# Linear attention with a routed expert layer: the residual's normalisation moved, late gathers by sequence, the mask of heads on ScalarE

## What was changed

Three things. In routing, ScalarE no longer writes the residual x + xn, and it copies back the centred weights of the step before (`s - 3`) instead of those that TensorE makes in the same step; the residual of all 16 sequences is written during the three sequences of early attention. GpSimd gathers sequences 0 to 3 in pairs as before and every later one by itself, with fewer waits between rounds. In attention, the product of `QB` (sums of keys and values) with the mask of heads, one VectorE instruction per sequence on 128 x 432 elements, becomes one ScalarE activation per head, each on 128 x 27 elements with the head's column of the mask as its scale; with `H = 16` these are sixteen per sequence. They stand after `q_by_row(s)` and ahead of `attention_T(s - 1)` in ScalarE's list.

```diff
--- before.py
+++ after.py
@@ -447,24 +447,24 @@
                             in_=row(s * TPS + t, 0, ROW), in_offset=None,
                         ).then_inc(scattered[g][j % 2], 16)
 
-            for pair_of in range(SEQS // 2):
-                g = pair_of // (GSEQ // 2)
-                if pair_of % (GSEQ // 2) == 0:
+            together = [(0, 1), (2, 3)] + [(s,) for s in range(4, SEQS)]
+            for seqs in together:
+                g = seqs[0] // GSEQ
+                if seqs[0] % GSEQ == 0:
                     for b in range(2):
                         pool.wait_ge(y_stored[b], 16 * (BODIES * (g + 1) + 1))
                     pool.wait_ge(gidx_ready, g + 1)
-                if pair_of == 0:
+                if seqs[0] == 0:
                     for h in range(GROUPS):
                         for u in range(2):
                             pool.wait_ge(scattered[h][u], 16 * TPS * TOPK * GSEQ // 2)
-                if pair_of * 2 < EARLY:
-                    pool.wait_ge(fin_step, min(pair_of * 2 + 2, EARLY))
+                    pool.wait_ge(fin_step, EARLY)
                 for k in range(TOPK):
-                    for u in range(2):
-                        s = pair_of * 2 + u
+                    for s in seqs:
+                        u = s % 2
                         apart = s >= EARLY and k < APART
-                        if pair_of or k:
-                            pool.wait_ge(added[u], 16 * TPS * (pair_of * TOPK + k))
+                        if k and s < EARLY or s > 1 and not k:
+                            pool.wait_ge(added[u], 16 * TPS * (s // 2 * TOPK + k))
                         for t in range(TPS):
                             n = (s * TPS + t) * TOPK + k
                             where = bass.IndirectOffsetOnAxis(ap=gidx[:, n:n + 1], axis=0)
@@ -520,6 +520,8 @@
                     xn_T(s + 1, 1 - u)
                 act.wait_ge(d_ready, s + 1)
                 act.activation(ez[u][:, :, :], ex[u][:, :, :], ACT.Exp).then_inc(exp_ready, 1)
+                if not isinstance(s, int) or s > SLOTS:
+                    centred(s - (SLOTS + 1), GB[1 - u])
                 if after:
                     norm(row_tile(s + 1), s + 1, NBR, RR, E - 1).then_inc(norm_done, 1)
                 act.wait_ge(comb_ready, s + 1)
@@ -527,11 +529,6 @@
                                comb[u][:, :, :], ACT.Copy, scale=1.0 / ALPHA).then_inc(row_ready, 1)
                 act.wait_ge(ct_done, ready(s))
                 act.activation(xc[u][:, L:SK], CTB[u][:, 0:P], ACT.Copy).then_inc(ct_ready, 1)
-                if g or not isinstance(s, int) or s >= SLOTS:
-                    centred(s - SLOTS, GB[u])
-                if after:
-                    act.wait_ge(norm_done, s + 2)
-                    norm(res_tile(s + 1), s + 1, NB, ONER)
 
             act.sem_inc(xnT_ready, SLOTS)
             act.sem_inc(ct_ready, SLOTS)
@@ -554,8 +551,6 @@
                 norm(xn_tile(s), s, NB, RSTD).then_inc(xn_ready, 1)
             xn_T(0, 0)
             norm(row_tile(0), 0, NBR, RR, E - 1).then_inc(norm_done, 1)
-            act.wait_ge(norm_done, 1)
-            norm(res_tile(0), 0, NB, ONER)
             route(step, act.Fori, lambda g: None, second_part)
 
 
@@ -632,8 +627,20 @@
                 act.wait_ge(pr_ready, s * HALVES)
                 act.activation(qrow[:], CB[:, 0:BY_ROW * P], ACT.Copy).then_inc(qrow_ready, 1)
 
+            def own_heads(s, u):
+
+                act.wait_ge(s_done, s + 1)
+                act.wait_ge(red_done, since(s, 1) * REDS)
+                by_head = "p (c h) -> p h c"
+                for h in range(H):
+                    i = act.activation(sm[u].rearrange("p t c -> p (t c)").rearrange(by_head, h=H)[:, h, :],
+                                       QB[:, 0:(TPS - 1) * OV].rearrange(by_head, h=H)[:, h, :], ACT.Copy,
+                                       scale=headones[:, h:h + 1])
+                i.then_inc(sm_ready, 1)
+
             def sequence(s, u, before, more):
                 q_by_row(s)
+                own_heads(s, u)
                 if before:
                     attention_T(s - 1)
                 if more:
@@ -644,11 +651,14 @@
                 features(first, first % 2)
                 for s in range(first, first + count):
                     sequence(s, s % 2, s > first, s < first + count - 1)
+                    for r in range(s * SEQS // EARLY, (s + 1) * SEQS // EARLY):
+                        norm(res_tile(r), r, NB, ONER)
                 attention_T(first + count - 1)
                 act.wait_ge(fin_step, first + count)
 
-            for k in range(SEQS - SLOTS, NE // 2):
-                centred(k, GB[k % 2])
+            for k in range(SEQS - SLOTS - 1, NE // 2):
+                centred(k, GB[(k + SLOTS) % 2])
+            act.wait_ge(norm_done, SEQS)
             early(0, EARLY)
             act.wait_ge(b1_in, 16)
             act.wait_ge(tabs_ready, GROUPS)
@@ -1331,9 +1341,6 @@
                     normalise(s - 1)
                 if parts:
                     add_part(s - 1, 1 - u, 1, second)
-                dve.wait_ge(s_done, s + 1)
-                TT(sm[u][:, :, :], QB[:, 0:(TPS - 1) * OV].rearrange("p (t c) -> p t c", c=OV),
-                   headmask.unsqueeze(1).broadcast_to([P, TPS - 1, OV]), ALU.mult).then_inc(sm_ready, 1)
                 for r in range(HALVES):
                     with_q(s, u, r)
                     if r + 2 < HALVES:
```

## The computation

```python
xn = layernorm(x)                                   # over the 128 features
# linear attention, 16 heads of 8 features, causal
q = (elu(q) + 1) * 8 ** -0.5 ; k = elu(k) + 1       # q, k, v = xn @ W_qkv.T, by heads
num[l] = sum over m <= l of (q[l] . k[m]) v[m] ;  den[l] = sum over m <= l of q[l] . k[m]
attn = (num / max(den, 1e-6)) @ W_out.T
# routed experts: 32 experts, the top 4 of each token
t = xn * rsqrt(mean(xn * xn) + 1e-5) * norm_scale
w, idx = softmax of the top 4 of (t @ gate_w.T + gate_b)
h = swiglu(t @ w1[e].T + b1[e]) ;  ffn = xn + sum over e in idx of w[e] * (h @ w2[e].T + b2[e])
out = x + attn + ffn                                # x + xn is the "residual" of the change
```

## Baseline

| | |
|---|---|
| Time, median of 3 | 839.31 us |
| Profiled execution, its own time | 842.94 us |
| Span of its profile | 841.1 us |
| Granted TensorE clock, mean | 0.966 of full speed |
| VectorE (DVE) busy | 693.0 us, 82% |
| TensorE (PE) busy | 669.5 us, 80% |
| GpSimd (POOL) busy | 589.6 us, 70% |
| ScalarE (ACT) busy | 371.5 us, 44% |
| Chain that ended last, by engine | POOL 38%, PE 24%, issue 14%, DVE 8%, ACT 5% |

### Profiler output for the unedited kernel

One profiled execution on the slowest core, in us unless ns is written; L12 is line 12 of the kernel. 1 busy time (PEld: TensorE's weight loads), 2 busy tenths in 40 slices (PEclk: granted clock), 3 DMA queues, 4 the chain that ended last, 5 costly groups with the idle time before them and its releaser, 6 DMA issues.

```text
span 841.1 us, 18318 instructions
## 1 busy us (share of the span) xinstructions
PE 669.5 (80%) x4346; PEld 549.0 (65%) x4346; DVE 693.0 (82%) x2009; ACT 371.5 (44%) x1035; POOL 589.6 (70%) x516
## 2 busy tenths in 40 slices
PE   0425654658988899999699999979999999989975
PEld 0414433426767899999689899946666676666654
DVE  5886786848875898999489899859999999999965
ACT  2747667631104677777477777731112112221100
POOL 0177777777777777660688888787877878788760
PEclk9999999999996999999799999999999999999987
DMA  8722234355322777775688888642332323223220
GB/s 274 293 94 99 106 116 146 138 172 166 119 85 82 223 235 237 229 233 171 148 207 206 205 211 213 214 107 73 70 72 69 68 75 62 75 69 69 73 32 25
DMA packets 111453, 116.89 MB, mean 139 GB/s; under 512 B 16400, under 2 KB 93168, under 8 KB 111280
## 3 DMA queue, kind: packets, MB, share of 16 engines
q1 hardware_dynamic: 79728, 78.62, 30.2%
q0 software_dynamic: 31680, 37.78, 18.1%
HBM read 59.52 MB, written 56.82 MB: 138 GB/s over the span
## 4 chain that ended last, share of the span: by engine, by line
POOL 38%; PE 24%; issue 14%; DVE 8%; ACT 5%; DMA 5%; SPq 2%; ACTq 1%; DVEq 0%; POOLq 0%
POOL xres L476 18%; POOL W L472 13%; POOL xr L472 7%; PE kvb L697 3%; PE kvb L761 3%; PE bank L761 3%; PE ob L770 3%; DMA xin<-expert_rows 2%; PE kvb L690 2%; ACT xn L490 2%; PE bank L752 2%; DVE es L1273 1%; PE bank L681 1%; DVE es L1280 1%; ACT xres L490 1%
## 5 line engine op out<-in xcount | busy, mean ns | idle before, releaser
L445 POOL DMA_INDIRECT expert_rows<-xr,sidx x256 | 256.7, 1003 | 118.9 <-issue 81.0
L476 POOL DMA_INDIRECT xres<-expert_out,gidx x100 | 160.3, 1603 | 58.8 <-issue 30.2
L472 POOL DMA_INDIRECT W<-expert_out,gidx x96 | 109.5, 1140 | 29.5 <-issue 29.5
L580 ACT ACTIVATE es<-ob,xin 128x128 f32<-128x128 f32 x320 | 99.7, 363 | 66.8 <-PE ob L770 63.4
L824 PE MATMUL bank<-es,cst 128*128 128x512 f32 x192 | 100.9, 621 | 17.4 <-DVE es L1256 17.4
L1202 DVE COPY es<-W 128x384 f32 x320 | 105.8, 371 | 8.1 <-issue 5.4
L761 PE MATMUL kvb<-es 128*128 128x128 f32 x640 | 100.9, 281 | 0.3
L770 PE MATMUL ob<-es 128*128 128x128 f32 x640 | 98.8, 277 | 0.8 <-DVE es L1218 0.8
L761 PE MATMUL bank<-es 128*128 128x128 f32 x640 | 98.9, 278 | 0.0
L1210 DVE TENSOR_SCALAR es<-bank 128x256 f32<-128x256 f32 x160 | 66.9, 418 | 31.9 <-PE bank L761 29.7
L1273 DVE TENSOR_TENSOR es<-bank,es 128x512 f32<-128x512 f32 x128 | 85.9, 680 | 3.5 <-PE bank L824 3.4
(11 more groups left out here) (161 smaller groups left out, 1293.0 us busy)
## 6 DMA issues: line engine op xcount, KB each, us to landing
xin<-expert_rows SPq DMA_DIRECT2D x320, 80.0 KB
expert_out<-es SPq DMA_DIRECT2D x40, 512.0 KB
W<-weights SPq DMA_DIRECT2D x1, 6144.0 KB, 18.7
expert_rows<-zeros SPq DMA_DIRECT2D x66, 80.0 KB, 18.0
spill<-xc SPq DMA_DIRECT2D x16, 320.0 KB, 2.2
expert_rows<-xr,sidx POOLq DMA_INDIRECT x256, 2.3
xc<-spill SPq DMA_DIRECT2D x16, 256.0 KB, 3.1
out<-xres SPq DMA_DIRECT2D x16, 256.0 KB, 3.3
```

Of the source, the lines that this page charges most:

```text
L445: pool.indirect_dma_start(out=xs[g][:, :], out_offset=bass.IndirectOffsetOnAxis(ap=sidx[:, n:n + 1], axis=0), in_=row(s * TPS + t, 0, ROW) ...
L472: pool.indirect_dma_start(out=kept(s, k, s >= GSEQ)[:, t * E:(t + 1) * E], out_offset=None, in_=yd[g][:, :], in_offset=where).then_inc(add ...
L476: pool.indirect_dma_start(out=xres[:, (s * TPS + t) * E:(s * TPS + t + 1) * E], out_offset=None, in_=yd[g][:, :], in_offset=where, compute ...
L580: m = act.activation(yo[q][:, h * E:(h + 1) * E], YB[q % 2][:, h * E:(h + 1) * E], ACT.Copy, scale=xin[q][:, ds(es[h] + (h * ROW + E), 1)])
```

## On the chip

Faster: a run takes 1.7% less time than it did.

The changed kernel takes 825.88 us (median of four runs, 825.31 to 826.97), against 839.66 us before on the same chip (four runs, 837.64 to 842.96). The ratio is 0.9834, 95% interval 0.9800 to 0.9867: 13.8 us less. The profiled execution took 825.31 us, that of before 842.94, so between the two profiles stand 17.6 us; the run that was profiled before lay 3.3 us above its median.

A forecast was written before the change was run, and what follows sets the result against it. The prediction took ScalarE to hold up routing, with VectorE's needs setting the shortened step. Its sum was 839.3 - 22 (routing) + 6 (late attention) - 7 (gather wait) = 816; it predicted 817 us, 8 chances in 10 for 803 to 831.

The forecast's parts named there:

- Routing: Loop per sequence, held up by ScalarE: step falls from 8.8 to about 6.6 us, up to 31 us, taken as 24.
- Early attention: Stage after the routing loop: ScalarE has idle gaps for most of the 64 moved activations; charged 2 us.
- 22 us pass through: Before the second expert group: GpSimd's last scatters end some 25 us before it starts, so 22 us of gain remain.
- The mask: Late attention: sixteen activations, 2.8 us, delay the copy of transposed attention; each sequence grows 0.5 us, +6 us over twelve.
- the forecast path: Late attention: output projection ends 2 us later, and prefix sums behind it give VectorE work about 0.5 us late.
- The way to the other side: Late attention: at 0.35 us per small activation, 36 us lost over twelve, routing gives 12: about 850 us; slower had chance 0.04.
- The 7.0 us wait: Late attention: gathering by sequence completes sequence 14 about 17 us sooner, so VectorE's wait for it disappears, -7 us.

## Looking back

### Why the prediction was right, and where it missed

The prediction was 817 us with a range of 803 to 831; 825.88 came, 9 us above its centre. Direction and range held; two of its steps missed, and one of the two came near in size by luck.

**The main cause.** The gain of 1.7% is that of the routing part. With the routing part alone the kernel took 822.22 us against 835.45, a ratio of 0.983, the same as the full change's 0.9834. The routing part stops ScalarE from writing the residual inside the loop and lets it copy the centred weights a step later; which of the two gives how much was not tried apart. The other two parts of the change nearly cancel: gathering by sequence is worth 7.2 us with the mask on VectorE (815.05 against 822.22), and the mask on ScalarE, where the change put it, costs 7 to 10 us.

**Routing, right in mechanism.** The forecast was that ScalarE holds the loop up, that a step falls from 8.8 to 6.6 us and that the stage gives 24 us. The reduction's wait for the exponential fell from 25.4 to 1.7 us, steps came to 6.4 and 6.7 us, and the stage gave 21.6. The term was 24 us, taken down by judgement from 14 steps at 2.2 us, and 2.4 too large: the twelve steps whose ends can be compared gave 1.8 us each, 22 in all, the last two of the old loop having been short already (7.25 and 6.61 us).

**Early attention, right in the main.** Charged at 2 us for the moved activations (the mask's, which stand there too, were not in the sum); the stage grew by 0.5, from 77.4 us to 77.9. In the other runs with the residual there it took 72.6 to 80.7 us, so single profiles do not fix this term better.

**"22 us pass through", the first miss.** The prediction said that GpSimd's scatters end some 25 us before the second group of tiles starts, and so leave room for 22. That was read rightly from the trace before: the last was issued at 375.1 us and takes 2.3 to land, and the loads of the second group start at 402.72. But GpSimd's chain does not move with routing. The scatters are issued one after the other, 1.27 us apart, and the last was issued at 379.1, 4 us later than before, while the first group of tiles was done 26.8 us sooner: 21.1 from its earlier start and 5.7 in the stage. Of these 5.7 us only part is sure: the stage took 139.5 us before and 138.4 in a second profile of the old code with spare scatters, with a granted clock of 0.52 and 0.53 in its first 6 us; it took 133.8 us in the changed kernel (clock 0.94 there) and 134.2 to 137.5 in the other runs with its routing and no spare scatters. The slack was used up: the loads waited 6.6 us for the last scatter, and the gap between the groups grew by 6.4 us. Eight more scatters made the changed kernel slower by 1.3% (833.77 us, ratio to before 0.9959, against 0.9834) and left the kernel before where it was (ratio 1.0014, 0.9972 to 1.0057). So what reached the second group was not what routing gave but what the scatters left: the 25.3 us of room between their landing and the loads, less the 4 us by which they slipped and 0.8 from landing to load, 20.5 us. That it lies near the forecast 22 is luck.

**The mask, right in its mechanism, the second miss in its size.** The prediction had the sixteen activations hold up the copy of the transposed attention, and each late sequence 0.5 us longer, 6 us over twelve. The activations took 2.92 us (2.8 forecast), and TensorE waited 22.1 us over late attention for the copy behind them, 0.8 before. VectorE's wait for the prefix sums, the forecast path, grew from 0.7 to 5.9 us; its wait for the output projection, which the prediction did not name, from 6.3 to 13.9. Undisturbed sequences grew from 20.6 to 21.0 or 21.1 us, as forecast. But about every third took 22.7 us: there TensorE's granted clock fell, as in this stretch (windows of the changed kernel; the column ahead of the last two is the clock):

```profile
613.00:617.00 4.00, 3.37 (x31) 3.18 (x29) 4.00 (x8) 0.93 (x2) 3.39 (x3) 1.00 0.27 33
617.00:622.00 5.00, 5.00 (x31) 5.00 (x31) 3.65 (x9) 0.00 (x0) 4.09 (x4) 0.66 0.22 26
```

The clock's mean of 0.66 over 617 to 622 us means that it stood at its lower level, 1.2 GHz, for about two thirds of that time. The eight matmuls at the head of TensorE's prefix sums took 1.14 us before, at 657.43 us and full clock, and 1.69 us here. Four sequences of this length, against one of 21.6 us before, and the slower rest make 0.92 us more per sequence on average (238.24 us for eleven against 207.35 us for ten), 11 us over twelve instead of 6. With the activations behind the copy, the kernel took 808.23 us: TensorE's wait of 22.1 us fell to 0.8, and most sequences took 20.1 to 20.3 us. That is the gain which the change left lying, 1.7% more.

**The way to the other side** put each small activation at 0.35 us and came to about 850 us; its own terms (-12 for routing, +36 for late attention, -7 for the wait) make 856. One activation did take 0.36 us, but they started 0.18 us apart, so the sixteen held up the copy by what the forecast said.

The Trainium skill, "ScalarE: Activation LUTs", section "Rules for kernel authors", has a budget of about 0.3 us per activation and 0.83 ns per element; by it sixteen of 27 elements, added up as if each waited for the one before, would be an estimated 5.2 us. In this trace one took 364 ns, but sixteen in a row took 2.92 us, 0.18 us apart, as they overlap. The measurement decides; for this run of independent activations the spacing was the price, not the duration.

**The gathers: the wait went, but it was not a separate term.** The 7.0 us wait disappeared as forecast. The sum took it beside the 6 us of slower sequences as if both counted. The run with paired gathers and everything else of the change took 825.49 us, ratio 0.9861 (0.9816 to 0.9906): no wait for rows there either. Once late attention is 11 us longer, the rows of sequence 14 are there in time in either order. The wait is gone twice over, and the order of the gathers pays only where VectorE keeps its pace: with the mask left on VectorE the kernel took 815.05 us with gathers by sequence and 822.22 in pairs.

**The sum.** Forecast: 839.3 - 22 + 6 - 7 = 816. Measured at the same places, by the two profiles: -20.4 at the start of the second group, -1.4 in it, +4.1 in late attention (+11 from slower sequences, -7.0 from the wait), together -17.7. The medians moved by 13.8, mostly as the profiled run of before was 3.3 us above its median.

### What to carry to other kernels

An engine that works through a list is late for everything behind what is put into it: work moved to an idle engine goes behind the instruction that others wait for, not just into the engine's spare time. The same sixteen activations cost 7 to 10 us ahead of one copy; with them behind it, the kernel was 7 us faster than with the mask on VectorE, and 5 of these lay in late attention.

When a stage gets shorter, look for the chain that does not move with it: here the scatters, 1.27 us apiece, ended 4 us later than before and not 22 us sooner, and set the start of the next stage. And a wait that vanishes is worth its length only if the engine that waited was not going to be late anyway.

### What the runs showed of the hardware

TensorE's granted clock stood at its lower level for most of the shortened routing, which it did not in the profile of before (windows of the changed kernel; mean clock ahead of the last two columns):

```profile
50.00:80.00 30.00, 18.73 (x80) 11.52 (x80) 27.72 (x139) 21.37 (x54) 22.69 (x25) 0.93 0.26 97
80.00:160.00 80.00, 53.66 (x198) 31.79 (x198) 70.02 (x353) 45.69 (x119) 61.10 (x63) 0.52 0.44 152
```

Over 80 to 160 us TensorE was busy 53.66 of 80 us at a clock of 0.52; the old loop ran 80 to 182 us at 1.00 with 56.50 of 102 us busy. But the old loop met the lower level too: in the profile of the kernel before with eight spare scatters, which are issued only later, the clock was 0.50 over 140 to 182 us, and early attention began at 183.3 us, as at full clock (183.5). In the new loop, five steps took 6.4 us each in a stretch at 0.78 (56 to 92 us) and 6.7 in the same stretch at 1.00 with the gathers in pairs. So the lower clock cost routing nothing that these profiles show. The Trainium skill, "TensorE: Matmul & The Clock Gate", Part 1, says that the array has two clocks, 1.2 and 2.4 GHz; long stretches of this trace at 1.00 and at 0.50 to 0.53 agree. Why routing is granted the lower one at all, in some executions of either loop, and why the late sequences fall to it in every third one when the copy is held up and in fewer when it is not, these runs do not settle.
